# Scores and weighing in eight array tiles of 64 rows and 32 columns, one PSUM bank per head parity, and written-out groups

### Which function is being tuned?

```python
def local_attention(q, k, v):
    b, h, n, d = q.shape
    w = WINDOW                                  # 32
    nw = n // w
    bq, bk, bv = (t.reshape(b, h, nw, w, d) for t in (q, k, v))
    def look(t):
        p = jnp.pad(t, ((0, 0), (0, 0), (1, 0), (0, 0), (0, 0)))
        return jnp.concatenate([p[:, :, :nw], p[:, :, 1:]], axis=3)
    bk2, bv2 = (look(bk), look(bv))
    ...
    mask = (it < jb) | (it > jb + w) | (jb == -1)
    sim = jnp.einsum('bhwie,bhwje->bhwij', bq, bk2) * QK_SCALE
    sim = jnp.where(mask, -jnp.finfo(sim.dtype).max, sim)
    attn = jax.nn.softmax(sim, -1)
    out = jnp.einsum('bhwij,bhwje->bhwie', attn, bv2)
    return out.reshape(b, h, n, d)

for i in range(DEPTH):                          # 6
    x = attn_layer(shift_tokens(x), Wqkv[i], q_scale[i], k_scale[i], Wo[i]) + x
    x = ffn_layer(shift_tokens(x), ln_g[i], ln_b[i], W1[i], b1[i], W2[i], b2[i]) + x
```

### What was edited?

Keys lose their zero blocks: both heads of a pair lie in the same columns, the even head on partitions 0 to 63 and the odd one on 64 to 127. Values lose theirs likewise. A score or weighing matmul now takes the 64 rows of one head and 32 columns of the array and moves 64 columns; there are twice as many. Even heads go to one PSUM bank and odd heads to the other, so the two banks of scores (and of weighed outputs) are complete only when all groups are done. ScalarE copies keys and values with one activation per bank. The masks are put after the waits of the weighing. Every engine's eight groups of a layer are written out, and only the loop over six layers is left.

```diff
         norm2, norm2_c, rnorm = sb("norm2", [P, 2, H, 2]), sb("norm2_c", [P, 2, H]), sb("rnorm", [P, 2, H])
         roped = sb("roped", [P, 2, S])
         q_t = sb("q_t", [P, 2, GROUPS, P])
-        k_t = sb("k_t", [P, 2, GROUPS, 2 * KEYS])
-
-        values = sb("values", [P, 2, 4, 2, GROUPS, DH])
-        neg_max, sums, inverse = sb("neg_max", [P, H]), sb("sums", [P, H]), sb("inverse", [P, H])
-        probs, probs_t = sb("probs", [P, S]), sb("probs_t", [P, GROUPS, P])
-        outs, outs_t = sb("outs", [P, S]), sb("outs_t", [P, 8, P])
+
+        k_t = sb("k_t", [P, 2, GROUPS, KEYS + WIN])
+
+        values = sb("values", [P, 2, 4, GROUPS, DH])
+
+        neg_max, sums, inverse = sb("neg_max", [P, 2, GROUPS]), sb("sums", [P, 2, GROUPS]), sb("inverse", [P, 2, GROUPS])
+        probs, probs_t = sb("probs", [P, GROUPS, 2, DH]), sb("probs_t", [P, GROUPS, P])
+        outs, outs_t = sb("outs", [P, GROUPS, 2, DH]), sb("outs_t", [P, 8, P])
         x_chunk, xn, sq, xc = sb("x_chunk", [P, CH]), sb("xn", [P, CH]), sb("sq", [P, CH]), sb("xc", [P, CH])
         hidden = sb("hidden", [P, FT, CH])
         var_eps, rstd = sb("var_eps", [P, 4]), sb("rstd", [P, 4])
...
@@ -1493,8 +1495,9 @@
 
             return (u + by) % NCH
 
-        score = lambda half: psum[:, half, :]
-        weighed_bank = lambda half: psum[:, 2 + half, :]
+        score = lambda h: psum[:, h, :]
+        weighed_bank = lambda h: psum[:, 2 + h, :]
+        rows = [slice(0, DH), slice(DH, P)]
         windows = [slice(WIN * w, WIN * w + WIN) for w in range(4)]
...
             def stage_keys(p, ends):
 
                 for h in range(2):
-                    rows = slice(h * DH, (h + 1) * DH)
-                    sp.dma_start(k_t[rows, 1 - p, :, h * KEYS:h * KEYS + WIN], k_t[rows, p, :, bass.ds(h * KEYS + P + ends * (1 - 2 * h) * KEYS, WIN)]).then_inc(keys_staged, 16)
+                    sp.dma_start(k_t[rows[h], 1 - p, :, 0:WIN], k_t[rows[h], p, :, bass.ds(P + ends * WIN, WIN)]).then_inc(keys_staged, 16)
 
             def stage_values(to):
 
                 for h in range(2):
                     low, high = slice(h * DH, h * DH + WIN), slice(h * DH + WIN, (h + 1) * DH)
...
@@ -1601,10 +1603,8 @@
             sp.wait_ge(act_took, FIRST.index(V1) + 1)
             stage_values(0)
             with sp.Fori(0, LAYERS) as l:
-                group(l, 0, first=True)
-                with sp.Fori(1, NCH - 1) as u:
-                    group(l, u)
-                group(l, NCH - 1, last=True)
+                for u in range(NCH):
+                    group(l, u, first=u == 0, last=u == NCH - 1)
             sp.wait_ge(dve_took, count("dve", "last", None, W))
             stage(x_chunk, xb, chunk_column(NCH - 1), CH, chunk_staged)
...
 
+            def turn_pairs(src, bank):
+                for m in range(4):
+                    mm = pe.transpose(psum[:, bank, m * P:(m + 1) * P], src[:, m, :, :].rearrange("p h d -> p (h d)"), consts["ident"])
+                mm.then_inc(unit, 1)
+
...
             def turn_outs(u, n, bank):
                 half = (O0, O1).index(u)
-                pe.wait_ge(out_left, 2 * n + half + 1)
-                turn_unit(outs[:, half * CH:(half + 1) * CH], bank)
+                pe.wait_ge(out_left, 2 * n + 2)
+                turn_pairs(outs[:, half * HALF:(half + 1) * HALF, :, :], bank)
 
...
@@ -1680,29 +1685,30 @@
                 for half in range(2):
                     pe.matmul(score(half), ident16[:], mask[:, bass.ds(t, 1), :].to_broadcast([P, 8, 2 * WIN]), start=True, stop=False)
 
-            def make_scores(half, p):
-
-                for g in range(half * HALF, (half + 1) * HALF):
-                    at = (g % HALF) * P
+            def make_scores(p):
+
+                for g in range(GROUPS):
                     for w in range(4):
-                        keys = k_t[:, p, g, :].rearrange("p (h k) -> p h k", k=KEYS)[:, :, WIN * w:WIN * w + DH]
-                        mm = pe.matmul(score(half)[windows[w], at:at + P], q_t[:, p, g, windows[w]], keys, start=False, stop=(g % HALF == HALF - 1))
-                mm.then_inc(scored, 1)
+                        for h in range(2):
+                            mm = pe.matmul(score(h)[windows[w], g * DH:(g + 1) * DH], q_t[rows[h], p, g, windows[w]],
+                                           k_t[rows[h], p, g, WIN * w:WIN * w + DH], start=False, stop=(g == GROUPS - 1))
+                            if g == GROUPS - 1 and w == 3:
+                                mm.then_inc(scored, 1)
 
             def turn_probs(u, n, bank):
                 half = (PT0, PT1).index(u)
-                pe.wait_ge(exped, 2 * n + half + 1)
-                turn_unit(probs[:, half * CH:(half + 1) * CH], bank)
+                pe.wait_ge(exped, 2 * n + 2)
+                turn_pairs(probs[:, half * HALF:(half + 1) * HALF, :, :], bank)
 
...
             def weigh(p):
 
-                for half in range(2):
-                    for g in range(half * HALF, (half + 1) * HALF):
-                        at = (g % HALF) * P
-                        for w in range(4):
-                            mm = pe.matmul(weighed_bank(half)[windows[w], at:at + P], probs_t[:, g, windows[w]], values[:, p, w, :, g, :],
-                                           start=True, stop=True)
-                    mm.then_inc(weighed, 1)
+                for g in range(GROUPS):
+                    for w in range(4):
+                        for h in range(2):
+                            mm = pe.matmul(weighed_bank(h)[windows[w], g * DH:(g + 1) * DH], probs_t[rows[h], g, windows[w]],
+                                           values[rows[h], p, w, g, :], start=True, stop=True)
+                            if g == GROUPS - 1 and w == 3:
+                                mm.then_inc(weighed, 1)
 
...
@@ -1765,24 +1771,21 @@
             pe.wait_ge(dve_took, TOOK_FIRST["dve"] + PER_GROUP["dve"])
             pe.wait_ge(out_loaded, 16)
             with pe.Fori(0, LAYERS) as l:
-                with pe.Fori(0, NCH) as u:
+                for u in range(NCH):
                     g = NCH * l + u
                     layer_ahead = l + (u + 1) // NCH
                     layer_behind = l + (u + NCH - 1) // NCH
                     for q in range(4):
                         p = q % 2
                         n = 4 * g + q
-                        for v in (M0, M1):
+                        for v in HEADS:
                             bank_free(g, q, v)
+                        pe.wait_ge(keys_staged, 32 * (n + 1))
+                        pe.wait_ge(values_staged, 128 * (n + 1))
+                        pe.wait_ge(act_took, count("act", g - (q == 0), (q - 1) % 4, PT1))
                         put_masks(4 * in_batch(u) + q)
-                        pe.wait_ge(act_took, count("act", g - (q == 0), (q - 1) % 4, PT1))
-                        pe.wait_ge(values_staged, 128 * (n + 1))
-                        for v in (E0, E1):
-                            bank_free(g, q, v)
                         weigh(1 - p)
-                        pe.wait_ge(keys_staged, 32 * (n + 1))
-                        for half in range(2):
-                            make_scores(half, p)
+                        make_scores(p)
                         for v in ORDER[q]:
                             bank = BANKS[q][v]
                             bank_free(g, q, v)
...
-                    act.activation(values[0:DH, slot, window, 0, :, :], by_head(src)[0:DH], ACT.Copy)
-                    dst, src, func = values[DH:P, slot, window, 1, :, :], by_head(src)[DH:P], ACT.Copy
+                    dst, src, func = values[:, slot, window, :, :], by_head(src), ACT.Copy
                 elif u in (KT0, KT1):
                     r = (KT0, KT1).index(u)
-                    act.activation(k_t[0:DH, slot, 4 * r:4 * r + 4, WIN:WIN + P], as_tiles[0:DH], ACT.Copy)
-                    dst, src, func = k_t[DH:P, slot, 4 * r:4 * r + 4, KEYS + WIN:KEYS + WIN + P], as_tiles[DH:P], ACT.Copy
+                    dst, src, func = k_t[:, slot, 4 * r:4 * r + 4, WIN:KEYS], as_tiles, ACT.Copy
                 elif u in (QT0, QT1):
...
@@ -1887,7 +1888,7 @@
                 take(u, FIRST_TILE[n], 0, 4 + n % RING, n + 1, len(before), PER_GROUP["act"] if n == len(FIRST) - 1 else 0)
             prime(ACT.Exp)
             with act.Fori(0, LAYERS) as l:
-                with act.Fori(0, NCH) as u:
+                for u in range(NCH):
                     g = NCH * l + u
...
-            def shift(half, n):
-
-                dve.wait_ge(scored, 2 * n + half + 1)
-                heads = slice(8 * half, 8 * half + 8)
-                dve.tensor_reduce(neg_max[:, heads], by_head(score(half)), AX.X, ALU.max, negate=True).then_inc(maxed, 1)
-                dve.wait_ge(maxed, 2 * n + half + 1)
-                dve.tensor_tensor(by_head(probs[:, half * CH:(half + 1) * CH]), by_head(score(half)),
```

(44 more changed lines are left out.)

### What does the profiler show before the change?

The page is one execution under the profiler, slowest core; times in us unless marked ns, Lnnn a source line. Parts: engine busy times, 40 slices in busy tenths (PEclk is TensorE's granted clock), DMA queues, the critical chain, the costliest instruction groups (busy, mean ns, idle before and its releaser), DMA issues. The chain is left out here.

```text
span 7505.8 us, 161360 instructions
## 1 busy us (share of the span) xinstructions
PE 6795.0 (91%) x55494; PEld 3973.4 (53%) x55494; DVE 4951.0 (66%) x10360; ACT 4000.8 (53%) x7175; POOL 3189.1 (42%) x1555
## 2 busy tenths in 40 slices
PE   7999989989989999998799899998989989998998
PEld 3444444444544434443466666666666666666665
DVE  5667666766543355554677777777777777777775
ACT  3445444544423334444566666666666656666664
POOL 1101111011100001111677777767777777777775
PEclk9999999999989979998899999999999999999999
DMA  0000000000000000000212212222121122112122
GB/s 33 4 1 1 4 1 2 3 1 1 23 0 0 8 1 1 1 1 2 61 39 44 59 43 44 55 46 44 41 63 42 42 56 48 41 43 62 39 44 55
DMA packets 334341, 206.60 MB, mean 28 GB/s; under 512 B 240520, under 2 KB 268848, under 8 KB 333248
## 3 DMA queue, kind: packets, MB, share of 16 engines
q1 hardware_dynamic: 333632, 196.17, 11.1%
HBM read 39.70 MB, written 2.10 MB: 6 GB/s over the span
## 5 line engine op out<-in xcount | busy, mean ns | idle before, releaser
L1619 POOL TENSOR_TENSOR D_roped<-D_by_cos,D_by_sin 128x1024 f32<-128x1024 f32 x388 | 917.4, 2364 | 1025.5 <-DVE D_by_sin L1929 1021.7
L1621 POOL TENSOR_TENSOR D_rnorm<-D_norm_c,const_minus_half 128x16 f32<-128x16 f32 x388 | 1133.5, 2921 | 0.0
L1880 ACT ACTIVATE D_probs<-D_probs 128x512 f32<-128x512 f32 x384 | 241.7, 630 | 1089.9 <-DVE D_probs L1955 1085.2
L488 DVE TENSOR_REDUCE A_att_part_max<-A_psum 128x1 f32<-128x512 f32 x1024 | 660.5, 685 | 193.4 <-PE A_psum L372 193.1
L1625 POOL TENSOR_TENSOR D_roped<-D_roped,D_rnorm 128x1024 f32<-128x1024 f32 x388 | 737.9, 1902 | 59.2 <-POOL D_rnorm L1621 10.5
L478 POOL TENSOR_TENSOR A_att_inverse_wide<-A_att_inverse,A_att_one 128x512 f32<-128x512 f32 x64 | 66.5, 1039 | 1530.3 <-DVE A_att_inverse L499 1530.3
L381 PEld LDWEIGHTS A_psum<-const_ident,A_att_probs 128*128 128x128 f32 x4096 | 442.7, 142 | 428.2 <-issue 258.4
L1934 DVE TENSOR_REDUCE D_norm<-D_square 128x8 f32<-128x512 f32 x776 | 527.2, 679 | 200.5 <-ACT D_square L1866 200.5
L1866 ACT ACTIVATE D_square<-D_psum 128x512 f32<-128x512 f32 x776 | 467.5, 602 | 298.7 <-DVE D_by_sin L1929 179.7
L446 ACT ACTIVATE A_att_probs<-A_psum,A_att_neg_max 128x1024 f32<-128x1024 f32 x512 | 565.7, 1110 | 92.9 <-DVE A_att_neg_max L493 92.9
L449 ACT ACTIVATE A_att_probs_t<-A_psum 128x512 f32<-128x512 f32 x512 | 304.8, 595 | 581.0 <-PE A_psum L381 581.0
(11 more groups left out here) (262 smaller groups left out, 13829.7 us busy)
## 6 DMA issues: line engine op xcount, KB each, us to landing
D_values<-D_values SPq DMA_DIRECT2D x1544, 64.0 KB, 2.0
D_k_t<-D_k_t SPq DMA_DIRECT2D x386, 64.0 KB, 2.3
D_x_chunk<-D_xb SPq DMA_DIRECT2D x98, 128.0 KB, 2.3
D_x_tile<-D_xa SPq DMA_DIRECT2D x390, 32.0 KB, 1.8
D_table<-local_rotary SPq DMA_DIRECT2D x14, 640.0 KB, 7.3
B_w<-gated_w SPq DMA_DIRECT2D x2, 2048.0 KB, 10.4
D_q_w<-local_qkv SPq DMA_DIRECT2D x7, 512.0 KB, 3.3
D_k_w<-local_qkv SPq DMA_DIRECT2D x7, 512.0 KB, 5.6
```

The source lines that it names most:

```text
L488: dve.tensor_reduce(self.part_max[:, h, c:c + 1], self.scores[h][:, c * CH:(c + 1) * CH], AX.X, ALU.max).then_inc(self.part_maxed, 1)
L1619: pool.tensor_tensor(roped[:, which, :], by_cos[:, which, :], by_sin[:, which, :], ALU.add).then_inc(cos_sin_added, 1)
L1621: pool.tensor_tensor(rnorm[:, which, :], norm2_c[:, which, :], consts["minus_half"][:, 0:H], ALU.pow).then_inc(rnorm_made, 1)
```

### How fast was the old version?

| | before |
|---|---|
| median of 3 runs | 7519.84 us |
| profiled execution: own time, span | 7507.56 us, 7505.8 us |
| busy share of the span: PE, PEld, DVE, ACT, POOL | 91%, 53%, 66%, 53%, 42% |
| mean granted TensorE clock | 0.966 |
| local stack alone, 4400 to 5100 us: busy us of 700 for PE, PEld, DVE, ACT, POOL | 630.81, 435.36, 524.29, 438.13, 504.46 |
| granted clock in that stretch | 0.98 |
| weight load of 32 columns for the weighing (L1703): count, busy, mean of one | 12352, 368.0 us, 118 ns |

### What was predicted before the run?

TensorE was taken to bound the local stack (630.81 of 700 us busy), a ScalarE loop close behind. 7519.84 less 250 (array time) less 160 (idles) gave 7110 us, range 6980 to 7320 us.

### What happened to the run time?

New time over old: 1.0233, so slower.

The changed kernel takes 7698.75 us (median of four runs, 7677.83 to 7702.94) against 7519.62 us for the kernel before, run beside it: a ratio of 1.0233, with a 95% interval of 1.0214 to 1.0253. It is 2.3% slower, where 5% faster was forecast. The profiled execution spans 7676.1 us.

The account below looks back on a forecast made before the run.

Parts of the forecast that it names:

- that of the rate: Scores and weighing on TensorE: 128 records and their weight loads can start in about 0.9 us; 1.1 us taken for each.
- The saving: Scores and weighing on TensorE: 2 x 0.65 = 1.3 us freed a tile, 250 us over 192 tiles.
- The idles it wanted to close: Most of 105.4 us of masks waiting for ScalarE's squares and 96.4 us of issue idle at loop start; 160 us added.
- the second limit: Local stack: a loop through ScalarE, from scores and exponential to probabilities, runs close behind TensorE; dropped copies save 2.3 us a tile.
- the later end of the first score bank: Scores: costs little, since the shift waits behind the taking of the outputs anyway; no size given.
- The rival it named: TensorE starts records no faster, 28 ns each: two steps add 3.5 us a tile, 8040 us; slower by over 0.2%: 0.13.

### Why was the prediction wrong?

The prediction read the local stack of six layers as held by TensorE (631 of 700 us busy), with a loop through ScalarE close behind. It forecast 7110 us: 250 us from halving the array time of scores and weighing, 160 us from idles that ScalarE's dropped copies and the written-out groups would close. The kernel took 7698.75 us against 7519.62.

**The step that failed** was that of the rate: "if TensorE can start 128 records and their weight loads in that time", taken as granted at 1.1 us a step. It was read off eight weight loads that started close together. Eight are a burst that lay ready; the steps need 512 instructions on end. The array does run them at about 11 ns a matmul record, 1.47 us for 126, but they have to be fetched. TensorE's instructions arrive in packets of 16 KB, in the changed kernel one for every 235 matmul and load records, hardly ever two within 3 us. The two steps before the change used up 256 records in 3.6 us, just about that rate; after it they ask for 512 in some 2.8 us. The main cause of the slower kernel is this: TensorE ran out of instructions within scores and weighing, 376 us idle in the scores alone, 2.0 us in each tile where the saving in array time was 0.8 us. The saving was mis-sized too: where no pause fell in (a tile with the values unit placed between them), the two steps took 1.41 and 1.48 us up to the next start against 1.77 and 1.87 before, so 0.75 us less in a tile, 144 us in all, and not 1.3 us and 250.

Three runs show it. With only the number of instructions doubled, in the kernel before, by splitting each matmul in two of 64 columns, on the old tiles and the old layout, the pause appeared (198 us from 4000 to 7400 us) and the time rose to 7902 us; of the 2.1 us that a tile grew there, the pause makes 1.3. With 1.9 us of long matmuls placed between weighing and scores, the idle of the scores fell to 30 us, with all eight-tile matmuls in place. With half of the head pairs left out of scores and weighing, so that the two steps fit into 256 instructions, it fell to 14 us and the changed kernel took 7138 us, while the kernel before with the same cut took 7296. That the pauses end as a packet lands rests on the times of the packets: 177 of 178 pauses in the scores end 1.1 to 1.7 us after the end of one, and all 153 do in the kernel before with its matmuls split. The fetch itself was not varied, and how many instructions TensorE holds ahead stays open.

**The clock fell behind some of the pauses.** After one the granted clock stood at 0.57, and the values unit of TensorE, untouched by the change, took 3.25 for 1.94 us; over all tiles it grew from 1.97 to 2.54 us, and with the pause gone from the scores (values placed ahead of them) it was at 2.15. The Trainium skill (TensorE: Matmul & The Clock Gate, "What's actually happening") ties the lower level to how busy TensorE was just before; the trace agrees, with 1.03 and 1.96 us of idle ahead of that stretch. But a pause does not always cost the clock: behind one of 1.51 us it was at 1.00, and in the kernel before with split matmuls, whose pauses are shorter (1.3 us in the mean), it kept its 0.98 and the values unit took 2.11 us. The prediction had no term for it.

**The account of a tile** from 4000 to 7400 us, 19.88 us before and 20.86 after: weighing -0.66, scores -0.14, idle before masks -0.45 and before weighing -0.27, against the scores' pause +2.00, the values unit +0.57 and the query unit +0.08. That makes +1.1 us where the tile grew by 0.98; over 192 tiles 0.98 us is 188 us, and 179 were measured. So the gains were real, 1.5 us a tile, and the pause with the lower clock took back 2.6.

**The idles it wanted to close** did shrink. The one at the start of a group fell from 96 to 13 us, and putting the hardware loop back costs 137 us. The wait before the masks moved: no longer ScalarE's squares (105 us) but its copies of the probabilities (85 us). The prediction named ScalarE as the second limit. The trace of the changed kernel shows rather a loop in which VectorE has most: 11.5 us from the maximum of the scores to the last rotary product of the keys, then ScalarE's square and two copies, then masks, weighing and scores. The prediction held that the later end of the first score bank would cost little. VectorE's wait for the scores grew from 38 to 361 us (4000 to 7400 us), by about the 327 us of the pause in that stretch; with half of the head pairs, where the pause is all but gone, it is 10 us. ScalarE's busy time fell by 476 us and it only waited longer. This loop is why the 1.9 us of other matmuls between weighing and scores brought nothing (7764 us): they stand in the same stretch as the pause that they replaced. Placing 3.7 us there cost more, 8049 us.

**The rival it named** for a slower kernel, no record started faster than now, 8040 us, was in the right place and of the wrong kind: records do start about 11 ns apart, and then the supply stops. A slower kernel of any kind had a chance of 13%.

What the change would bring in full with instructions at hand was not measured; with half of the head pairs it is 159 us, and there the kernel before had an advantage of its own (see the last section). An order in which the scores come ahead of the weighing, which would part the two bursts without lengthening the loop, was not tried.

### What carries over to other kernels?

Before cutting matmuls into smaller tiles, count the instructions of the densest stretch, weight loads included, and hold them against what the fetch brought in the trace at hand: here packets of 16 KB that hardly ever start within 3 us of each other, and 2.4 us from the start of one until TensorE goes on. A burst of 256 matmuls and loads ran through in 1.4 us, and one of 512 did not. A step that is already near that rate may gain nothing from a faster array unless the matmuls get fewer too. To spread a burst, use work that stands in that place anyway and outside of the loop that sets the tile; filler inside the loop costs what the stall did.

### What did the runs show of the hardware?

- Eight tiles of 64 rows and 32 columns get more done at a time than four of 128 rows: 126 matmul records of 64 columns took 1.47 us on eight tiles and 2.00 us on four, where 64 records of 128 columns took 1.95 us. It is not twice as much.
- Idle named "issue" in the middle of a straight run of matmuls was missing instructions; nothing in the kernel's semaphores shows it, and only the packets of the instruction queue tell: 177 of 178 such pauses end 1.1 to 1.7 us after a packet's end.
- In the kernel before with half of the head pairs left out, TensorE's instruction queue brought nothing at all from 4400 to 5100 us; only the other queue is left, below. TensorE's 10077 matmul and load records in these 700 us are some 1,080 for a group of about 75 us, where the full kernel has some 1,610 for a group of 80 us, and 79 packets in 700 us. So this hardware loop, with its shorter body, was not fetched again, and its start then cost nothing: the "issue" idle at the loop's start, 96 us in the full kernel, is not among its waits. At which length that turns was not measured.

```profile
q1 hardware_dynamic: 62224, 33.20, 20.8%
q14 instruction: 5, 0.04, 0.0%
```

- The Trainium skill (Runtime: NRT & Kernel Launch, "Instruction fetch mechanics") says that a taken branch out of the pages held forces a fetch. The trace agrees: 110 us at 42 group starts with the loop in the changed kernel, 13 us without, and each of the 42 waits ends 3.4 us (median) after a packet of the instruction queue began.
